# Flamingo gated cross-attention: GpSimd's context, bias and deviation operations take one slot each, behind the slot's subtraction

### What is the reference?

```python
def _L0_xattn_ref(query, key, value, ...):        # 16 heads of 32
    Q = query @ Wq.T + bq; K = key @ Wk.T + bk; V = value @ Wv.T + bv
    ...                                           # split into heads
    energy = jnp.einsum('bhqd,bhkd->bhqk', Q, K) / scale
    attn = jax.nn.softmax(energy, axis=-1)
    x = jnp.einsum('bhqk,bhkd->bhqd', attn, V)
    ...                                           # join the heads
    return x @ Wo.T + bo

def _reference_tuple_inner(x, W_r, W_k, W_v, mu_r, mu_k):
    x_prev = jnp.concatenate([jnp.zeros((B, 1, C), x.dtype), x[:, :-1, :]], axis=1)
    xr = mu_r * x + (1.0 - mu_r) * x_prev
    xk = mu_k * x + (1.0 - mu_k) * x_prev
    r = jax.nn.sigmoid(jnp.einsum('btc,dc->btd', xr, W_r))
    k_act = jnp.square(jax.nn.relu(jnp.einsum('btc,dc->btd', xk, W_k)))
    return r * jnp.einsum('btc,dc->btd', k_act, W_v)

x = x + jnp.tanh(g_xattn[0]) * _L0_xattn_ref(_layernorm(x), ctx_1024, ctx_1024, ...)
x = x + jnp.tanh(g_ffn[0]) * _L0_ffn_ref(_layernorm(x), ...)
```

### Which lines change?

GpSimd's function for a context half becomes two, one that scales and one that subtracts. In each slot the subtraction of the probabilities now comes first, and at most one other operation (or the pair that makes `rstd`) behind it: scaling in slots 9 and 12, the context's subtraction in 10 and 14, the bias in 11 and 15, the deviation in 13. Before, both operations on a half stood ahead of slots 9 and 12, the bias ahead of 10 and 14, the deviation ahead of 13. A wait for the first item's `ctx_lo` is added before two fills at the start.

```diff
--- before.py
+++ after.py
@@ -398,11 +398,14 @@
                 nc.gpsimd.tensor_tensor(probs_lo[u % HALVES][:, :, :], probs[u % 2][:, :, :], probs_hi[u % HALVES][:, :, :],
                                         ALU.subtract).then_inc(probs_lo_ready, 1)
 
-            def context_lo(b, n, half):
+            def context_scaled(b, n, half):
                 pool.wait_ge(ctx_hi_ready, 2 * b + half + 1)
                 cs = slice(half * C // 2, (half + 1) * C // 2)
                 raw = ctx_raw[n % 2][:, cs, :]
                 nc.gpsimd.tensor_tensor(raw, raw, ctx_scale[:, n % 2:n % 2 + 1].unsqueeze(2).to_broadcast([P, C // 2, S]), ALU.mult).then_inc(ctx_scaled, 1)
+
+            def context_lo(b, n, half):
+                cs = slice(half * C // 2, (half + 1) * C // 2)
                 pool.wait_ge(ctx_scaled, 2 * b + half + 1)
                 nc.gpsimd.tensor_tensor(ctx_lo[n % 2][:, cs, :], ctx_raw[n % 2][:, cs, :],
                                         ctx_hi[n % 2][:, cs, :].bitcast(F32), ALU.subtract).then_inc(ctx_lo_ready, 1)
@@ -417,14 +420,19 @@
                 if n == 0:
                     pool.wait_ge(w_lo_ready["k"], 1)
                     pool.wait_ge(w_lo_ready["q"], 1)
+                    pool.wait_ge(ctx_lo_ready, 2)
                     for i, stack in enumerate(k_stack):
                         nc.gpsimd.memset(stack[MROW:SROWS, :, :], -MAX_UNIT).then_inc(minus_rows, 1)
                         pool.wait_ge(minus_rows, i + 1)
                 for k in range(H):
+                    if has(n - 2):
+                        probs_rest(s - 2, n - 2, k)
                     if k in (9, 12) and has(n + 1):
-                        context_lo(s + 1, n + 1, (k - 9) // 3)
-                    if k in (10, 14) and has(n - 3):
-                        bias(s - 3, n - 3, (k - 10) // 4)
+                        context_scaled(s + 1, n + 1, (k - 9) // 3)
+                    if k in (10, 14) and has(n + 1):
+                        context_lo(s + 1, n + 1, (k - 10) // 4)
+                    if k in (11, 15) and has(n - 3):
+                        bias(s - 3, n - 3, (k - 11) // 4)
                     if k == 13 and has(n + 1):
                         if n == -1:
                             pool.wait_ge(consts, 2)
@@ -433,8 +441,6 @@
                         pool.wait_ge(var_ready, s + 2)
                         nc.gpsimd.tensor_tensor(rstd[:, :], var_eps[:, :], minus_half[:, 0:T], ALU.pow)\
                             .then_inc(rstd_ready, 1)
-                    if has(n - 2):
-                        probs_rest(s - 2, n - 2, k)
 
             run(pool, step)
 
```

### What did one profiled run look like?

One profiled execution on the slowest core, in us unless ns is written; L12 is line 12 of the kernel. 1 busy time (PEld: TensorE's weight loads), 2 busy tenths in 40 slices (PEclk: granted clock), 3 DMA queues, 4 the chain that ended last, 5 costly groups with the idle time before them and its releaser, 6 DMA issues. The chain is left out here.

```text
span 3601.0 us, 84335 instructions
## 1 busy us (share of the span) xinstructions
PE 3476.2 (97%) x27796; PEld 2878.3 (80%) x27796; DVE 2640.7 (73%) x5834; ACT 2385.3 (66%) x4170; POOL 2061.1 (57%) x1830
## 2 busy tenths in 40 slices
PE   5999999999999999999999999978999999999999
PEld 4788888888888888888888888857777777777777
DVE  6787878787877777787878787757666666666664
ACT  3778788777787877778778777764444444444443
POOL 3676777777676767677777767662333333333333
PEclk9999999999999999999999999988999999999999
DMA  4544353444444444435354444331111111111111
GB/s 131 134 120 143 112 146 117 142 120 137 124 136 122 133 130 126 137 117 146 112 144 119 141 118 139 108 108 49 57 60 57 61 56 62 55 63 53 64 52 47
DMA packets 412454, 377.84 MB, mean 105 GB/s; under 512 B 31857, under 2 KB 326897, under 8 KB 412402
## 3 DMA queue, kind: packets, MB, share of 16 engines
q1 hardware_dynamic: 412402, 377.16, 35.0%
HBM read 242.30 MB, written 134.22 MB: 105 GB/s over the span
## 5 line engine op out<-in xcount | busy, mean ns | idle before, releaser
L398 POOL TENSOR_TENSOR probs_lo<-probs,probs_hi 128x512 f16<-128x512 f32 x1024 | 1182.5, 1163 | 587.7 <-ACT probs L457 587.5
L450 ACT ACTIVATE probs_hi<-bank,exp_scale 128x512 f16<-128x512 f32 x1024 | 702.8, 686 | 242.3 <-PE bank L863 229.2
L457 ACT ACTIVATE probs<-bank,exp_scale 128x512 f32<-128x512 f32 x1024 | 705.3, 689 | 85.7 <-POOL probs_lo L398 85.7
L763 DVE TENSOR_REDUCE row_max<-bank 128x2 f32<-128x512 f32 x1024 | 665.5, 682 | 9.0 <-PE bank L904 8.7
L1226 POOL TENSOR_TENSOR tanh_r<-tanh_r,y_sb 128x512 f32<-128x512 f32 x128 | 201.8, 1585 | 598.3 <-DVE tanh_r L1345 594.0
L904 PE MATMUL bank<-k_stack,q_stack 96*128 96x256 f16 x2048 | 397.6, 276 | 8.4 <-DVE row_max L763 6.0
L863 PE MATMUL bank<-q_stack,k_stack 97*128 97x256 f16 x2048 | 394.2, 273 | 2.4 <-DMA q_stack<-max_row 1.5
L885 PE MATMUL bank<-v_sb,probs_hi 128*128 128x65 f16 x2048 | 319.8, 196 | 44.8 <-POOL probs_lo L398 36.7
L1237 ACT ACTIVATE kact<-bank 128x512 f32<-128x512 f32 x128 | 76.6, 598 | 415.6 <-PE bank L1395 415.6
L885 PEld LDWEIGHTS bank<-v_sb,probs_hi 128*128 128x128 f16 x2048 | 196.9, 96 | 179.3 <-issue 77.4
L934 PE MATMUL bank<-ctx_hi,wk_hi 128*128 128x256 f32 x1024 | 311.6, 304 | 10.9 <-POOL ctx_lo L407 10.9
(11 more groups left out here) (166 smaller groups left out, 10711.9 us busy)
## 6 DMA issues: line engine op xcount, KB each, us to landing
k_stack<-parts_dram SPq DMA_DIRECT2D x384, 128.0 KB, 2.8
q_stack<-parts_dram SPq DMA_DIRECT2D x384, 128.0 KB, 2.8
ctx_raw<-in_ctx_t SPq DMA_DIRECT2D x64, 512.0 KB, 4.2
x_sb<-in_x SPq DMA_DIRECT2D x128, 256.0 KB, 3.1
parts_dram<-parts_k SPq DMA_DIRECT2D x128, 256.0 KB, 2.9
parts_dram<-parts_q SPq DMA_DIRECT2D x128, 256.0 KB, 2.5
res<-in_x SPq DMA_DIRECT2D x128, 256.0 KB, 2.8
x_dram<-res SPq DMA_DIRECT2D x128, 256.0 KB, 2.8
```

The costliest lines, as they stand in the source:

```text
L398: nc.gpsimd.tensor_tensor(probs_lo[u % HALVES][:, :, :], probs[u % 2][:, :, :], probs_hi[u % HALVES][:, :, :], ALU.subtract).then_inc(prob ...
L450: nc.scalar.activation(probs_hi[u % HALVES][:, :, :].rearrange("p a t -> p (a t)"), st_bank[u % 2][:, :], ACT.Exp, scale=exp_scale[:, n % ...
L457: nc.scalar.activation(probs[u % 2][:, :, :].rearrange("p a t -> p (a t)"), st_bank[u % 2][:, :], ACT.Exp, scale=exp_scale[:, n % 2:n % 2 ...
L763: nc.vector.tensor_reduce(row_max[:, u, :], s_bank[u % 2][:, :].rearrange("p (j t) -> p j t", j=T), AX.X, ALU.max).then_inc(max_ready, 1)
```

### How fast was the old version?

| what | value |
|---|---|
| median of 3 runs | 3606.65 us |
| profiled execution | 3602.97 us, span 3601.0 us |
| TensorE (PE) busy | 3476.2 us, 97% |
| VectorE (DVE) busy | 2640.7 us, 73% |
| ScalarE (ACT) busy | 2385.3 us, 66% |
| GpSimd (POOL) busy | 2061.1 us, 57% |
| `probs_lo` L398, GpSimd | 1024 of 1163 ns |
| `probs_hi` L450 and `probs` L457, ScalarE | 1024 of 686 ns each, and of 689 ns |

### What did the forecast say?

TensorE was taken to bound the attention pass. Waits of 2.2 and 0.9 us less 0.57 gave 2.5 us a step, 150 us over some 60 steps; a little under that sum gave 3740 us, range 3680 to 3785.

### Faster or slower?

The edit cost 5.1% of the run time.

The changed kernel takes 3787.96 us (median of 4 runs, 3787.29 to 3788.49) against 3606.09 us before (median of 4 runs): a ratio of 1.0506, 95% interval 1.0489 to 1.0523, or 182 us more.

A forecast was written before the change was run, and what follows sets the result against it.

The forecast's parts named there:

- The gain: TensorE's waits in the attention pass for `probs_lo`, three a step, were to go: -0.57 us a step.
- the sum: Keys' wait 2.2, plus transposes' wait 0.9, less 0.57: 2.5 us a step, 150 us over some 60 loaded steps.
- The wait for `ctx_lo`: At the keys, TensorE was to wait 2.2 us a step for the second half of `ctx_lo`, ending about 1221.7.
- The wait for the late bias: At the transposes of x, TensorE was to wait up to 0.9 us more, behind VectorE's sum with the second bias.
- The second term: The second bias, moved behind two more subtractions, was to delay the transposes of x by up to 0.9 us a step.
- The lost early start: GpSimd's first scaling was to start at about 1207.9, not 1206.55, waiting for the ninth subtraction: +1.35 us.

### Why was the prediction wrong in size, though right in direction?

The forecast was 3740 us, 3680 to 3785, slower with a chance of 0.88. Measured: 3787.96 us, 3 us above the range.

**The main cause, as forecast: two results of GpSimd come late at the end of a step.** With the subtraction of the probabilities first in each slot, the second half of `ctx_lo` (the context's low part, which the keys' matmuls read) and the second bias (added to the residual rows, whose sum on VectorE must end before TensorE transposes x) end behind more subtractions, and TensorE waits for both. With the same slots but each operation ahead of its slot's subtraction the kernel took 3632.7 us: standing behind the subtraction costs 155 us, one operation to a slot by itself 26 us. With the context operations put back and the second bias left out it took 3615.5 us, so 172 of the 182 us go with these two; that run also saves the 1.29 us of GpSimd's work that the second bias takes in each step.

**The gain was there.** The waits for `probs_lo`, 0.57 us a step, were expected to go, and none is left in the list of waits between 400 and 2500 us. They were about two to a step (112 in some 55 steps) and not three, as the forecast had it.

**The step that failed is the sum: two terms were missing from it, and the forecast was then set below it.** The terms summed to 2.5 us a step, 150 us over 60 steps, and the forecast took "a little under the full sum", 3740 us where the sum gives 3757. A step in which the clock stays up is 39.02 us long, against 36.52 us before: 2.5 us. Beyond that the sum put two things at nothing.

- The clock: in every second step TensorE's granted clock falls to 0.50 for some 3 us, and such a step takes 39.50 us. The 59 steps from the fifth deviation to the last are together 16 us longer than at 39.02 us each. That these 16 us are the clock's is an estimate from the lengths of the steps; no run took the falls out of the changed kernel alone.
- The opening: the first four steps, from the first deviation to the fifth, take 144.9 us where they took 130.2, 15 us more, though they have few or no loaded slots. The forecast counted the deviation ahead of `ctx_lo` with its 0.95 us of work alone. In the opening it waits for VectorE's statistics (4.49 us in the rows below, 5.99 us one step later), and the second half of `ctx_lo` now stands behind it. With the context operations put back, these four steps took 131.5 us; with each operation ahead of its subtraction, where `ctx_lo` still follows the deviation, 137.4 us.

```profile
51.42 0.20 POOL L440 TENSOR_TENSOR var_eps_a<-mean_var_a,eps_a 128x2 f32<-128x2 f32 x1 [4.49 <-DVE mean_var_a L781]
51.70 0.71 POOL L442 TENSOR_TENSOR rstd_a<-var_eps_a,minus_half 128x2 f32<-128x2 f32 x1
52.37 1.26 POOL L410 TENSOR_TENSOR ctx_lo<-ctx_raw,ctx_hi 128x512 fp32r<-128x512 f32 x1
```

150 + 16 + 15 = 181 us, where the two profiled executions lie 185.5 us apart; the rest lies before the first deviation and behind the last.

**That the sum met the 2.5 us is partly luck.** The wait for `ctx_lo` was put at 2.2 us a step and measured 1.92 us (103.8 us over 54 steps). The wait for the late bias was given 0.9 us and is 1.13 us in a step at the full clock. The forecast's own figures give 2.1 us for the first (a delay of 4.4 + 1.35 us against a slack of 3.6 us) and, with the transposes moved by as much, 0.6 us for the second: less the 0.57 us gained, 2.1 us a step in all.

**The second term was small on paper and not on the chip.** The mean wait for the late bias in the list of waits is only 0.60 us, because in every second step matmuls at half speed fill the time (0.17 us or nothing is left). Leaving the second bias out saved 96 us, while the keys went on waiting 1.93 us a step. With the context alone put back, the wait for the bias grew to 2.04 us and the kernel took 3732.2 us. So `ctx_lo` is not the one main cause by itself: late alone it costs 77 us, the bias late alone 117 us, both 172 us, each against the kernel with neither.

**The lost early start was not a term of its own.** The change makes the first scaling of a step wait behind the subtraction of slot 9, and so for that slot's probabilities. The forecast priced that at 1.35 us a step, and said that without it the loss would be about 70 us. With the first scaling alone put back ahead of that subtraction the kernel took 3769.1 us, 19 us less: GpSimd then waits 0.72 us for ScalarE's probabilities of slot 10. Where all stand ahead of their subtractions, the context's subtraction can run in that gap; no run parts the early start from that order.

### What carries over to other kernels?

On an engine that works in program order, putting first the operation that is waited for now delays the others. Compare how far each of them moves with its slack: here 0.57 us a step of waits was traded for a result with 3.6 us of slack, the second half of `ctx_lo`, that was moved some 5.5 us (3.6 us of slack and the 1.92 us that its consumer then waited). Before work that depends on nothing new is put behind work that waits for another engine, look whether it fills that wait. Where two late results stand one behind the other, the list of waits can show the second one too small (0.60 us a step here, where removing it saved about 1.6 us); a run that removes each, and one that removes both, shows what each costs alone and what they share.

### What did the runs show of the hardware that was not expected?

TensorE's clock fell after a wait of only about 2 us, and not in every step with such a wait. In the changed kernel, where TensorE waits 1.8 to 2.0 us for the context in every step, it fell in every second one (39.02 and 39.50 us by turns). With the second bias left out the keys waited as long, and it fell in 5 loaded steps. With the context put back, where the only long wait is the 2.04 us for the bias, it fell in 18 of the 59 steps from the fifth deviation to the last. It fell in no loaded step where the keys' wait was filled with matmuls, or where the longest regular wait was 1.09 us (each operation ahead of its subtraction). What decides in which of the steps it falls, no run here shows.

The rows show 1.00 and 0.50, with values between in 2 us rows in which it changes. The Trainium skill, TensorE: Matmul & The Clock Gate, What's actually happening, tells of two states, 1.2 and 2.4 GHz, set by how busy the engine has been recently. The trace agrees on the two levels, 0.50 and 1.00 of full speed.

What a fall costs depends on what follows it. Each loses about 1.7 us of clock time, but the step grows by 0.48 us where the matmuls would have waited anyway (39.50 against 39.02), and by about 1.5 us where they would not (39.65 against 38.1 us with only the context put back).
